# A two-image group norm, pair mix and blur: the first wave transposed as loaded, statistics by products, a reordered tail

## Chip, cores and metric

The kernel runs on one core of a Trainium2 chip. The metric is the device time of one execution in microseconds (us). Below, PE is TensorE, DVE is VectorE, ACT is ScalarE, POOL is GpSimd and SP is the engine that issues the transfers.

## What is computed

The input x has shape (2, 64, 64, 64): two images, 64 channels, 64 rows, 64 columns, all in fp32.

```
h  = gn(x)                      # group norm, 32 groups of 2 channels, eps 1e-5
a  = h @ Wa + ba ; b = h @ Wb + bb ; g = sigmoid(h @ Wg + bg)     # last axis, 64 x 64
x1 = x + (g * einsum('bijk,bikl->bijl', a, b)) @ Wo + bo
y  = gn(x1)
out = x1 + depthwise_conv(y, filt, stride 2, input dilated by 2, 4 x 4 filter)
```

Stride 2 over an input dilated by 2 leaves four taps of the filter that meet data: the element itself, its right neighbour, the one below, and the one below and right.

## The kernel before

A wave is 16 channels of both images; there are 4. A partition holds eight rows of one channel (partition = 8 x channel + row block), so a tile of one image and wave is 128 x 512. The statistics of a group lie over 16 partitions. DVE makes means and variances of each partition (`x_part`, `aggregate`), PE multiplies them by a mask `average` (`stat_product`, step 0), DVE forms the squared deviations (`deviation`), PE averages them (`stat_product`, step 1), DVE adds up the variance (`variance`), and POOL raises it to the power -0.5 (`inverse_root`). `nmu` (minus the mean) and `rstd` then are one value per partition and image, and `gn` = (x + nmu) * rstd is made by DVE for wave 0 and by POOL (`normalise`) for waves 1 to 3. Statistics of x come in three jobs (wave 0, wave 1, waves 2 and 3), those of x1 in one per wave.

PE transposes `gn` (`transposes`), so that the last axis lies over partitions, and the result `rt` is copied out of PSUM by ACT (`transposed_out`), for the second half of wave 0 by DVE. A wave is worked in two units of 8 channel images: `product_a`, `product_b`, `product_g` and `product_ab` on PE, with `a_out` and `gate_out` on ACT and `b_out` and `z_out` on DVE between them. `product_o` and `x1_out` end a wave. The blur follows two units behind: `x1_part`, statistics, `halo` on PE (the row of the next block), `halo_out` on ACT (that row, the column beside the block, and the mean's term), `filter_coefs` and `filter_base` on POOL, `filter_product` and `filter_base1` on ACT, `filter_right` on DVE and `add_products` on POOL. `add_bo` on POOL makes x + bo for all waves. `diag` holds four diagonal matrices with which PE applies the taps to one image of the last wave; DVE applies them to the other (`last_tap`).

Every engine has its own list of instructions, written out by hand in the functions at the end, and runs it in order. Semaphores join them. The first products are `idle_products` on zeros, which compute nothing. SP's list is: x of wave 0 (two transfers), the masks (`average` and `ident`), x of wave 1, the other parameters, x of waves 2 and 3, then eight stores, in the order of waves and images. The instructions between the start and the first `product_a` (line 617 is its product) and the list after the last unit are the two places that the change touches most.

Of the kernel before, what the change touches and what calls it, by code (L numbers as in the profile page):

```python
# [7 lines left out]
WAVES = 4  # L8
ROWS = 8
# [31 lines left out]
def preact_pair_mix_blur(nc, x, params, out):  # L41
# [6 lines left out]
    LAST = WAVES - 1  # L48
# [6 lines left out]
    with ctx:  # L55
# [13 lines left out]
        MASKS = ends[2]  # L69
# [5 lines left out]
        gn = sb("gn", [128, WAVES, ROWS, 2, D])  # L75
        xb = sb("xb", [128, WAVES, 2, ROWS, D])
# [23 lines left out]
        half = sb("half", [128, 4])  # L100
# [17 lines left out]
        masks_in, params_in = sem("masks_in"), sem("params_in")  # L118
# [4 lines left out]
        to_stat, stat_done, veps_ready = sem("to_stat"), sem("stat_done"), sem("veps_ready")  # L123
        minus_ready = sem("minus_ready")
        rstd_done, gn0_ready, gn_ready, xb_ready = sem("rstd_done"), sem("gn0_ready"), sem("gn_ready"), sem("xb_ready")
        t_done, rt_ready, rt0_dve = sem("t_done"), sem("rt_ready"), sem("rt0_dve")
# [21 lines left out]
        def nth(job, step):  # L148
            return 2 * job + step + 1

# [29 lines left out]
        def _(sp):  # L180
# [27 lines left out]
        def _(pool):  # L208
# [53 lines left out]
            inverse_root(0)  # L262
            pool.wait_ge(params_in, 16)
            pool.wait_ge(gn0_ready, 2)
# [5 lines left out]
            add_bo(2)  # L270
            inverse_root(2)
# [4 lines left out]
            pool.wait_ge(taps_ready, 1)  # L276
            for k in range(4):
                last = nc.gpsimd.tensor_scalar(diag[:, k, :], ident, taps[:, LAST, k:k + 1], 0.0, ALU.mult, ALU.add)
            last.then_inc(diag_ready, 1)
# [16 lines left out]
        def _(act):  # L296
# [20 lines left out]
            def halo_out(w):  # L317
# [3 lines left out]
                act.wait_ge(minus_ready, X1JOB + w + 1)  # L321
# [23 lines left out]
            transposed_out(0, 0)  # L345
            act.wait_ge(params_in, 16)
            for b in range(2):
                last = nc.scalar.activation(terms[:, :, b, 0:4].rearrange("p w (a b) -> p w a b", b=2),
                                            ftap[:, :, 1:4:2, 1:4:2], ACT.Copy)
            last.then_inc(taps_ready, 1)  # L350
            for g in range(UNITS):
                w, n = divmod(g, 2)
                if n == 0:
                    a_out(g)
                    if w >= 2:
                        halo_out(w - 2)
# [3 lines left out]
                else:  # L360
# [10 lines left out]
                    if w >= 2:  # L371
# [11 lines left out]
            act.wait_ge(nt_ready, WAVES)  # L383
            act.wait_ge(add_done, 2 * LAST - 2)
# [8 lines left out]
        def _(dve):  # L393
# [33 lines left out]

            def variance(job):
                n = columns(job)
                dve.wait_ge(stat_done, nth(job, 1))  # L430
                nc.vector.scalar_tensor_tensor(job_of(veps, job), ps_s[:, SQUARES:SQUARES + n], EPS, both_of(job)[:, 1, :],  # L431
                                               ALU.add, ALU.subtract).then_inc(veps_ready, 1)
# [55 lines left out]
            dve.wait_ge(minus_ready, 1)  # L488
            for n in range(2):
                for b in range(2):  # L490
                    last = nc.vector.tensor_scalar(gn[:, 0, 4 * n:4 * n + 4, b, :], xs[:, 0, b, 4 * n:4 * n + 4, :],
                                                   nmu[:, 0, 0, b:b + 1], rstd[:, 0, 0, b:b + 1], ALU.add, ALU.mult)
                last.then_inc(gn0_ready, 1)
            link(x_part(1, 1))
            dve.wait_ge(t_done, 2)
            for n in range(2):
                nc.vector.tensor_copy(rows_of(rt[:, 0, :], 1)[:, 8 * n:8 * n + 8],
                                      by_image(ps_ot[:, 1, :])[:, 8 * n:8 * n + 8]).then_inc(rt0_dve, 1)
            aggregate(1)
            x_part(2, 0)  # L500

            for g in range(UNITS):
                w, n = divmod(g, 2)
                if g == 0:
                    deviation(1)
                    b_out(0)
                    variance(1)
                    z_out(0)
                elif g == 1:
                    x_part(2, 1)  # L510
                    b_out(1)
                    x_part(3, 0)
# [16 lines left out]
                else:  # L529
                    b_out(g)  # L530
                    x1_part(w - 1, 0)
                    if w == LAST:
                        z_out(g)
                    x1_part(w - 1, 1)
# [33 lines left out]
        def _(pe):  # L568
# [4 lines left out]
            def stat_product(job, step):  # L573
                n = columns(job)
                pe.wait_ge(to_stat, nth(job, step))
                if step == 0:
                    if job >= 1:
                        pe.wait_ge(veps_ready, job)
                    nc.tensor.matmul(ps_s[:, MEANS:MEANS + 16].rearrange("p (s n) -> p s n", s=2)[:, :, 0:n], average,
                                     job_of(mv, job).rearrange("p n s -> p s n"), start=True,  # L580
                                     stop=True).then_inc(stat_done, 1)
                else:
                    pe.wait_ge(minus_ready, job + 1)
                    nc.tensor.matmul(ps_s[:, SQUARES:SQUARES + n], average, job_of(square, job), start=True,
                                     stop=True).then_inc(stat_done, 1)

            def transposes(w, n):
                if w == 0:
                    pe.wait_ge(gn0_ready, n + 1)
                else:  # L590
                    pe.wait_ge(gn_ready, w)
                    if w >= 2:
                        pe.wait_ge(x1_ready, 2 * w - 3 + n)
                for r in range(4):

                    last = nc.tensor.matmul(  # L596
                        ps_ot[:, n, 128 * r:128 * r + 128].rearrange("p (x t q) -> p t x q", t=2, q=8),
                        gn[:, w, 4 * n + r, :, :].rearrange("p b d -> p (b d)"),
                        ident.rearrange("p (t x q) -> p t x q", t=2, q=8), start=True, stop=True, is_transpose=True)
                last.then_inc(t_done, 1)  # L600
# [7 lines left out]
            def product_a(g):  # L608
                w = g // 2
                if g < 2:  # L610
                    pe.wait_ge(rt0_dve, g + 1)
                pe.wait_ge(rt_ready, 2 * w + 1)
# [46 lines left out]
            def product_o(w):  # L659
                pe.wait_ge(zt_ready, 2 * w + 2)  # L660
                if w == LAST:
                    pe.wait_ge(x1_ready, 2 * LAST)
                else:
                    pe.wait_ge(rt_ready, 2 * w + 3)
# [10 lines left out]
            def halo(w):  # L675

                pe.wait_ge(x1_ready, 2 * w + 2)
                pe.wait_ge(to_stat, nth(X1JOB + w, 0))
# [12 lines left out]
            idle_products(10)  # L691
            pe.wait_ge(masks_in, 16)
            stat_product(0, 0)
            idle_products(2)
            stat_product(0, 1)
            idle_products(7)
            transposes(0, 0)
            transposes(0, 1)
            idle_products(4)
            pe.wait_ge(params_in, 16)  # L700

            for g in range(UNITS):
                w, n = divmod(g, 2)
                if g == 0:
                    product_a(g)
                    stat_product(1, 0)
# [61 lines left out]
```

## Time and profile before

| | us |
|---|---|
| median of 2 runs (62.13 to 62.74) | 62.44 |
| the profiled execution's own time | 62.47 |
| its span | 60.6 |

The profile shows one execution. Its span is 1.87 us shorter than the device time of the same execution; what lies around it is in no row. The chain of waits is the work that ended last, followed back step by step; a timeline lists an engine's instructions with start and busy time. A row with "x8" merges eight instructions: its second number is the time from the first one's start to the last one's end (or their busy time in a group). One fp32 product of PE without transpose mode leaves two records, one in transpose mode leaves one.

### The profile page before, as it was taken

The numbers are of one execution on the slowest core, as the hardware profiler recorded it, in microseconds if no ns is written. First come the engines' busy times: TensorE is split into PE (matmuls) and PEld (weight loads), VectorE is DVE, ScalarE is ACT, GpSimd is POOL, SyncE is SP. The second block draws the span as 40 slices with busy tenths as digits, with TensorE's granted clock in tenths as the row PEclk, the third lists the DMA queues.
The fourth block names the chain that finished last, engine by engine and source line by source line (L and its number), as shares of the span: only waits on it lengthen the run. The fifth ranks groups of instructions, "written<-read, shape, count | busy, mean of one in ns | idle before, by whom it ended". The sixth has DMA issues, their size and how long they took to land.

```text
span 60.6 us, 2458 instructions
## 1 busy us (share of the span) xinstructions
PE 48.0 (79%) x1038; PEld 36.7 (61%) x1038; DVE 41.7 (69%) x111; ACT 29.4 (48%) x56; POOL 37.6 (62%) x51
## 2 busy tenths in 40 slices
PE   3999989998979957979999966989989895791000
PEld 3999868764756945757977735965577753420000
DVE  1074588857886592587588995589899964999700
ACT  5400005424584043766159999258892708990000
POOL 1000308539999599995470966984974986699400
PEclk9999999999999999999999999999999999999997
DMA  0899994000000000000000004031004013000494
GB/s 0 216 288 315 349 365 176 0 11 0 0 11 0 0 11 0 0 0 16 0 0 11 0 0 173 11 142 42 0 5 173 11 43 130 0 5 0 173 354 165
DMA packets 2603, 4.84 MB, mean 80 GB/s; under 512 B 288, under 2 KB 416, under 8 KB 2592
## 3 DMA queue, kind: packets, MB, share of 16 engines
q1 hardware_dynamic: 2592, 4.69, 22.5%
q8 instruction: 8, 0.13, 0.9%
q14 instruction: 3, 0.02, 0.1%
HBM read 2.59 MB, written 2.10 MB: 77 GB/s over the span
## 4 chain that ended last, share of the span: by engine, by line
PE 34%; DVE 15%; POOL 14%; ACT 9%; issue 8%; DVEq 2%; ACTq 0%; POOLq 0%
PE ps_ot L596 6%; PE ps_ag L617 6%; PE ps_ab L629 6%; POOL gn L240 5%; POOL rstd L218 4%; PE ps_ag L641 4%; PE ps_ot L669 4%; ACT gate L315 3%; POOL y L253 3%; DVE ps_ab L476 3%; DVE y L461 2%; DVE bsb L438 2%; DVEq L55 2%; DVE part L407 2%; ACT rt L302 2%
## 5 line engine op out<-in xcount | busy, mean ns | idle before, releaser
L253 POOL TENSOR_TENSOR y<-y,prod 128x512 f32<-128x512 f32 x11 | 14.0, 1274 | 4.9 <-DVE y L461 4.6
L218 POOL TENSOR_TENSOR rstd<-veps,half 128x2 f32<-128x2 f32 (+1 forms) x7 | 5.3, 756 | 11.1 <-DVE veps L431 11.1
L571 PE MATMUL ps_ab<-zeros 128*128 128x128 f32 x54 | 9.2, 334 | 1.0 <-DVE zeros L479 1.0
L247 POOL TENSOR_TENSOR xb<-xs,par 128x512 f32<-128x512 f32 x8 | 8.5, 1094 | 1.6 <-issue 1.6
L315 ACT ACTIVATE gate<-ps_ag,par 128x512 f32<-128x512 f32 x8 | 5.5, 687 | 7.4 <-PE ps_ag L641 7.3
L571 PEld LDWEIGHTS ps_ab<-zeros 128*128 128x128 f32 x54 | 8.4, 243 | 1.0 <-DVE zeros L479 1.0
L302 ACT ACTIVATE rt<-ps_ot 128x512 f32<-128x512 f32 x7 | 4.1, 595 | 9.5 <-PE ps_ot L596 9.5
L342 ACT ACTIVATE prod<-x,coef 128x512 f32<-128x512 f32 x11 | 7.6, 715 | 2.0 <-POOL coef L230 2.0
L308 ACT ACTIVATE at<-ps_ag,par 128x512 f32<-128x512 f32 x8 | 5.5, 688 | 4.2 <-PE ps_ag L617 4.1
L438 DVE TENSOR_TENSOR bsb<-ps_ab,par 128x512 f32<-128x512 f32 x8 | 5.5, 692 | 2.4 <-PE ps_ab L629 2.3
L403 DVE BATCH_NORM_STATS2 part<-xs 128x6 f32<-128x512 f32 x8 | 5.4, 684 | 2.4 <-DMA xs<-x 2.4
L617 PE MATMUL ps_ag<-rt,par 64*64 64x256 f32 x64 | 5.3, 399 | 1.8 <-ACT gate L315 1.8
L447 DVE TENSOR_TENSOR zt<-ps_ab,gate 128x512 f32<-128x512 f32 x8 | 5.5, 685 | 1.7 <-ACT gate L315 1.1
L653 PEld LDWEIGHTS ps_ab<-at,bsb 64*64 64x64 f32 x256 | 5.4, 134 | 1.9 <-issue 1.0
L596 PE MATMUL ps_ot<-par,gn 128*128 128x128 f32 x32 | 5.0, 285 | 1.4 <-POOL gn L240 1.0
L454 DVE TENSOR_TENSOR x<-ps_ot,xb 128x512 f32<-128x512 f32 x8 | 5.2, 686 | 1.0 <-PE ps_ot L669 1.0
L653 PE MATMUL ps_ab<-at,bsb 64*64 64x64 f32 x256 | 5.8, 221 | 0.2 <-DVE bsb L438 0.2
L629 PEld LDWEIGHTS ps_ab<-par,rt 64*64 64x64 f32 x256 | 4.6, 134 | 1.5 <-DVE zt L447 0.9
L629 PE MATMUL ps_ab<-par,rt 64*64 64x64 f32 x256 | 5.5, 223 | 0.0
L641 PE MATMUL ps_ag<-rt,par 64*64 64x256 f32 x64 | 5.2, 392 | 0.1
L407 DVE BATCH_NORM_STATS2 part<-x 128x6 f32<-128x512 f32 x8 | 5.2, 681 | 0.0
L669 PE MATMUL ps_ot<-par,zt 64*64 64x64 f32 x256 | 4.6, 221 | 0.2 <-DVE zt L447 0.2
(59 smaller groups left out, 71.1 us busy)
## 6 DMA issues: line engine op xcount, KB each, us to landing
xs<-x SPq DMA_DIRECT2D x8, 256.0 KB, 4.5
out<-y SPq DMA_DIRECT2D x8, 256.0 KB, 2.0
par<-params SPq DMA_DIRECT2D x1, 353.0 KB, 4.6
par<-params SPq DMA_DIRECT2D x1, 128.0 KB, 3.1
```

The costliest lines, as they stand in the source:

```text
L218: nc.gpsimd.tensor_tensor(job_of(rstd, job), job_of(veps, job), half[:, 0:columns(job)], ALU.pow).then_inc(rstd_done, 1)
L247: nc.gpsimd.tensor_tensor(xb[:, w, b, :, :], xs[:, w, b, :, :], bo.broadcast_to([128, ROWS, D]), ALU.add).then_inc(xb_ready, 1)
L253: return nc.gpsimd.tensor_tensor(y[:, w, b, :, :], y[:, w, b, :, :], prod[:, n % 2, k, :, :], ALU.add)
L315: nc.scalar.activation(gate[:, g % 2, :, :], ps_ag[:, :, 256:512], ACT.Sigmoid, bias=bcol[:, 1:2]).then_inc(gate_ready, 1)
L342: nc.scalar.activation(prod[:, n % 2, k, :, :], x1[:, w, b, 1:ROWS + 1, k:D + k], ACT.Copy, scale=coef[:, w, b, k + 2:k + 3]).then_inc(pro ...
L571: nc.tensor.matmul(bank[:, 0:128], zeros[:], zeros[:], start=True, stop=True)
L596: last = nc.tensor.matmul(ps_ot[:, n, 128 * r:128 * r + 128].rearrange("p (x t q) -> p t x q", t=2, q=8), gn[:, w, 4 * n + r, :, :].rearra ...
L617: last = nc.tensor.matmul(ps_ag[64 * t:64 * t + 64, b, 0:256].rearrange("p (c j) -> p c j", c=CH), W_A[64 * b:64 * b + 64, :], unit_images ...
L629: last = nc.tensor.matmul(ps_ab[64 * t:64 * t + 64, b, 256 + 64 * c:320 + 64 * c], unit_images(g, b, t)[:, c].rearrange("p r q -> p (r q)" ...
L641: last = nc.tensor.matmul(ps_ag[m:m + 64, t, 256:512].rearrange("p (r c q) -> p c r q", r=ROWS, q=8), W_G[64 * b:64 * b + 64, :], unit_ima ...
L653: last = nc.tensor.matmul(ps_ab[m:m + 64, t, 0:256].rearrange("p (r c q) -> p c r q", r=ROWS, q=8)[:, c], bsb[k, g % 2, b, c, :], at[k, g ...
L669: last = nc.tensor.matmul(ps_ot[64 * t:64 * t + 64, h ^ t, 64 * r:64 * r + 64], zt[64 * h:64 * h + 64, w, 128 * r + 64 * t:128 * r + 64 * ...
```

## The change

Wave 0 is no longer normalised before it is transposed. The mask `ident` comes by a transfer of its own, behind x of wave 0's first image, and `average` behind the second's. PE transposes x of wave 0 as loaded (`raw_transposes`: image 0 in transpose mode, image 1 as an ordinary product with the same mask, since its output lies at partitions 64 up). Because the data then have a channel per column, the statistics are needed along columns: `image_product` multiplies the per-partition means, variances and squared deviations, broadcast to 64 columns, by a strided `average`, which gives 16 values on all partitions. DVE subtracts the means in PSUM (`centre`, four pieces), POOL raises 16 values per partition instead of 2 to the power -0.5, and DVE multiplies them in while it copies out (`scaled_out`, four pieces). ACT's and DVE's copies of wave 0's transposes, its `gn` and its `minus` go.

Wave 1's statistics move from DVE to ACT: two copies with an accumulated sum, then two squares with an accumulated sum. Its first `stat_product` goes ahead of the first unit and its second stays behind `product_b(0)`.

Behind that: `variance(1)` ahead of `b_out(0)`, `x_part` one place earlier, `diag` on POOL ahead of `inverse_root(2)` instead of behind `add_bo(3)`, ACT's two copies of taps behind the first `a_out`, and DVE's `x1_part` of wave 0 ahead of `b_out(3)`. In the tail `halo_out` is split into `halo_row` and `mean_column`, the last wave's `mean_column` goes ahead of ACT's `filter_product(2, 0, 0)`, and on DVE `last_tap(1)` and `variance` go ahead of `filter_right(2, 0)`.

```diff
@@ sync
             load(0, 0)
+            sp.dma_start(par[:, IDENT:MASKS], params[:, IDENT:MASKS]).then_inc(ident_in, 16)
             load(0, 1)
-            sp.dma_start(par[:, 0:MASKS], params[:, 0:MASKS]).then_inc(masks_in, 16)
+            sp.dma_start(par[:, 0:IDENT], params[:, 0:IDENT]).then_inc(masks_in, 16)
@@ gpsimd
-            inverse_root(0)
+            pool.wait_ge(veps_ready, 1)
+            nc.gpsimd.tensor_tensor(rstd_image[:], veps_image[:], half[:], ALU.pow).then_inc(rstd_done, 1)
             pool.wait_ge(params_in, 16)
-            pool.wait_ge(gn0_ready, 2)
             add_bo(0)
             inverse_root(1)
             pool.wait_ge(rstd_done, 2)
             normalise(1)
             add_bo(1)
             add_bo(2)
+            pool.wait_ge(taps_ready, 1)
+            for k in range(4):
+                last = nc.gpsimd.tensor_scalar(diag[:, k, :], ident, taps[:, LAST, k:k + 1], 0.0, ALU.mult, ALU.add)
+            last.then_inc(diag_ready, 1)
             inverse_root(2)
@@ scalar
-            transposed_out(0, 0)
+            for b in range(2):
+                act.wait_ge(xs_in[1][b], 16)
+                last = nc.scalar.activation(prod[:, 0, b, :, :], xs[:, 1, b, :, :], ACT.Copy, accum_out=sums[:, b:b + 1])
+            last.then_inc(sums_ready, 1)
+            act.wait_ge(stat_done, nth(1, 0))
+            nc.scalar.activation(nmu[:, 0, 1, :], ps_s[:, MEANS:MEANS + 2], ACT.Copy, scale=-1.0 / (ROWS * D)).then_inc(minus_ready, 1)
+            act.wait_ge(minus_ready, 1)
+            for b in range(2):
+                last = nc.scalar.activation(prod[:, 1, b, :, :], xs[:, 1, b, :, :], ACT.Square, bias=nmu[:, 0, 1, b:b + 1],
+                                            accum_out=squares[:, b:b + 1])
+            last.then_inc(squares_ready, 1)
@@ scalar, tail
-            halo_out(LAST - 1)
+            halo_row(LAST - 1)
+            mean_column(LAST - 1)
...
+            mean_column(LAST)
             filter_product(LAST - 1, 0, 0)
+            halo_row(LAST)
             filter_product(LAST - 1, 0, 1)
-            halo_out(LAST)
@@ vector
+            def centre(u, n):
+                dve.wait_ge(t_done, n + 1)
+                bank = by_image(ps_ot[:, n, :])[:, 8 * u:8 * u + 8].rearrange("p i r q -> p r i q")
+                nc.vector.tensor_tensor(bank, bank, images(mu_image, u), ALU.subtract).then_inc(centred, 1)
...
             aggregate(0)
-            deviation(0)
-            variance(0)
-            x_part(1, 0)
+            dve.wait_ge(stat_done, nth(0, 0))
...
+            dve.wait_ge(images_done, 1)
+            nc.vector.tensor_copy(image_stats[:], ps_f[:, 16:48]).then_inc(mu_ready, 1)
+            dve.wait_ge(mu_ready, 1)
+            centre(0, 0)
+            dve.wait_ge(stat_done, nth(0, 1))
+            nc.vector.scalar_tensor_tensor(veps_image[:], ps_ag[:, 0, 0:16], EPS, image_stats[:, 16:32],
+                                           ALU.add, ALU.add).then_inc(veps_ready, 1)
+            centre(0, 1)
+            centre(1, 0)
             dve.wait_ge(rstd_done, 1)
...
+            for n in range(2):
+                last = scaled_out(0, n)
+            last.then_inc(rt0_ready, 1)
+            centre(1, 1)
+            for n in range(2):
+                last = scaled_out(1, n)
+            last.then_inc(rt0_ready, 1)
             x_part(2, 0)
@@ vector, tail
             deviation(job)
-            filter_right(LAST - 1, 0)
-            variance(job)
             dve.wait_ge(last_base, 1)
             dve.wait_ge(pad_ready, WAVES)
             last_tap(1)
+            variance(job)
+            filter_right(LAST - 1, 0)
             dve.wait_ge(halo_ready, WAVES)
@@ tensor
+            def image_product(out, column):
+                for b in range(2):
+                    last = nc.tensor.matmul(
+                        out[64 * b:64 * b + 64], column[:, b:b + 1].broadcast_to([128, D]),
+                        average.rearrange("p (t u c q) -> p u c t q", t=2, u=2, q=8)[:, :, :, :, 0], start=True, stop=True)
+                return last
+            def raw_transposes(b, n):
+                pe.wait_ge(xs_in[0][b], 16)
+                for r in range(4):
+                    last = nc.tensor.matmul(columns_of(n, r)[64 * b:64 * b + 64], xs[:, 0, b, 4 * n + r, :], by_t,
+                                            start=True, stop=True, is_transpose=(b == 0))
...
-            idle_products(10)
+            idle_products(5)
+            pe.wait_ge(ident_in, 16)
+            raw_transposes(0, 0)
+            raw_transposes(0, 1)
+            raw_transposes(1, 0)
             pe.wait_ge(masks_in, 16)
-            stat_product(0, 0)
-            idle_products(2)
-            stat_product(0, 1)
-            idle_products(7)
-            transposes(0, 0)
-            transposes(0, 1)
-            idle_products(4)
+            image_statistics(0)
+            raw_transposes(1, 1)
+            image_statistics(1)
+            pe.wait_ge(mu_ready, 1)
+            stat_product(1, 0)
+            idle_products(5)
             pe.wait_ge(params_in, 16)
```

## Rows read from the trace of the kernel before

**Rows 1.** The page: busy time by engine, and the granted clock.

```profile
PE 48.0 (79%) x1038; PEld 36.7 (61%) x1038; DVE 41.7 (69%) x111; ACT 29.4 (48%) x56; POOL 37.6 (62%) x51
PEclk9999999999999999999999999999999999999997
```

**Rows 2.** The chain of waits, 10.7 to 24 us: start, us, what.

```profile
10.72 0.59 PE ps_ag L617 x8
...
11.63 0.67 PE ps_ab L629 x32
...
13.97 1.53 POOL gn L240 x2
...
20.38 1.03 POOL rstd L218
...
23.08 0.66 PE ps_ot L596 x4
```

**Rows 3.** Timeline of PE, 1 to 11 us: start, us, line, work [idle before].

```profile
1.03 4.51 PE L571 MATMUL ps_ab<-zeros 128*128 128x128 f32 x20 [1.03 <-DVE zeros L479]
5.38 0.28 PE L579 MATMUL ps_s<-mv,par 128*128 128x4 f32 x2
...
6.24 0.38 PE L584 MATMUL ps_s<-square,par 128*128 128x2 f32 x2
6.49 1.81 PE L571 MATMUL ps_ab<-zeros 128*128 128x128 f32 x14
...
10.65 0.66 PE L617 MATMUL ps_ag<-rt,par 64*64 64x256 f32 x8
```

**Rows 4.** Timeline of DVE, 3 to 10.7 us.

```profile
3.33 1.39 DVE L403 BATCH_NORM_STATS2 part<-xs 128x6 f32<-128x512 f32 x2 [2.35 <-DMA xs<-x]
4.76 0.25 DVE L413 BATCH_NORM_AGGREGATE mv<-part 128x2 f32<-128x6 f32 x2
...
6.66 0.16 DVE L431 SCALAR_TENSOR_TENSOR veps<-ps_s,minus 128x2 f32<-128x2 f32 x1 [0.48 <-PE ps_s L584]
...
7.73 1.38 DVE L491 TENSOR_SCALAR gn<-xs,minus,rstd 128x256 f32<-128x256 f32 x4 [0.31 <-POOL rstd L218]
...
9.93 0.76 DVE L497 COPY rt<-ps_ot 128x256 f32<-128x256 f32 x2 [0.21 <-PE ps_ot L596]
```

**Rows 5.** POOL's groups by form, whole span: busy, mean ns of one.

```profile
L218 POOL TENSOR_TENSOR rstd<-veps,half 128x2 f32<-128x2 f32 x6 | 4.3, 712 | 10.4 <-DVE veps L431 10.4
L278 POOL TENSOR_SCALAR diag<-par,terms 128x128 f32<-128x128 f32 x4 | 1.4, 374 | 0.0
L218 POOL TENSOR_TENSOR rstd<-veps,half 128x4 f32<-128x4 f32 x1 | 1.0, 1019 | 0.7 <-DVE veps L431 0.7
L225 POOL TENSOR_TENSOR coef<-terms,rstd 128x10 f32<-128x10 f32 x4 | 0.8, 204 | 0.3
```

**Rows 6.** Timeline of POOL, 15 to 20 us, then its tail.

```profile
15.46 4.25 POOL L247 TENSOR_TENSOR xb<-xs,par 128x512 f32<-128x512 f32 x4
...
50.30 0.77 POOL L235 TENSOR_SCALAR y<-x,coef 128x512 f32<-128x512 f32 x1
...
52.95 3.84 POOL L253 TENSOR_TENSOR y<-y,prod 128x512 f32<-128x512 f32 x3
```

**Rows 7.** Timeline of DVE in the tail, 50 to 53.5 us.

```profile
51.10 0.75 DVE L461 SCALAR_TENSOR_TENSOR y<-x,coef,y 128x512 f32<-128x512 f32 x1 [0.74 <-POOL y L235]
...
51.95 1.55 DVE L476 SCALAR_TENSOR_TENSOR ps_ab<-x,terms,ps_ab 128x512 f32<-128x512 f32 x2
```

**Rows 8.** The page's transfer of the masks: KB, us to landing.

```profile
par<-params SPq DMA_DIRECT2D x1, 128.0 KB, 3.1
```

**Rows 9.** ACT's group of filter products on the page.

```profile
L342 ACT ACTIVATE prod<-x,coef 128x512 f32<-128x512 f32 x11 | 7.6, 715 | 2.0 <-POOL coef L230 2.0
```

**Rows 10.** PE's products on zeros alone, 7.5 to 8.5 us: busy, mean ns.

```profile
L571 PE MATMUL ps_ab<-zeros 128*128 128x128 f32 x8 | 1.1, 275 | 0.0
```

**Rows 11.** The same products, 1 to 5.3 us.

```profile
L571 PE MATMUL ps_ab<-zeros 128*128 128x128 f32 x20 | 4.5, 421 | 1.0 <-DVE zeros L479 1.0
```

More of the change, by code:

```diff
@@ L75, in preact_pair_mix_blur @@
         gn = sb("gn", [128, WAVES, ROWS, 2, D])
+        image_stats = sb("image_stats", [128, 32])
+        mu_image = image_stats[:, 0:16]
+        veps_image = sb("veps_image", [128, 16])
+        rstd_image = sb("rstd_image", [128, 16])
+        sums = sb("sums", [128, 2])
+        squares = sb("squares", [128, 2])
         xb = sb("xb", [128, WAVES, 2, ROWS, D])
@@ L99, in preact_pair_mix_blur @@
         diag = sb("diag", [128, 4, 128])
-        half = sb("half", [128, 4])
+        half = sb("half", [128, 16])
         warm = sb("warm", [128, 1])
@@ L149, in nth, with given @@
             return 2 * job + step + 1
+        def given(job, step):
+            return 2 * (job - 1 if job > 1 else job) + step + 1
         def job_of(tile, job):
@@ L275, in _ @@
             add_bo(3)
[L276 to L279, printed above, removed]
             filter_coefs(0)
@@ L354, in _ @@
                     a_out(g)
+                    if g == 0:
+                        for b in range(2):
+                            last = nc.scalar.activation(terms[:, :, b, 0:4].rearrange("p w (a b) -> p w a b", b=2),
+                                                        ftap[:, :, 1:4:2, 1:4:2], ACT.Copy)
+                        last.then_inc(taps_ready, 1)
                     if w >= 2:
-                        halo_out(w - 2)
+                        halo_row(w - 2)
+                        mean_column(w - 2)
                     gate_out(g)
@@ new lines, in image_product, with image_statistics @@
+            def image_product(out, column):
+                for b in range(2):
+                    last = nc.tensor.matmul(
+                        out[64 * b:64 * b + 64], column[:, b:b + 1].broadcast_to([128, D]),
+                        average.rearrange("p (t u c q) -> p u c t q", t=2, u=2, q=8)[:, :, :, :, 0], start=True, stop=True)
+                return last
+            def image_statistics(step):
+                pe.wait_ge(to_stat, step + 1)
+                if step == 0:
+                    nc.tensor.matmul(ps_s[:, MEANS:MEANS + 2], average, job_of(mv, 0)[:, :, 0], start=True,
@@ L581, in stat_product @@
                                      stop=True).then_inc(stat_done, 1)
-                else:
-                    pe.wait_ge(minus_ready, job + 1)
-                    nc.tensor.matmul(ps_s[:, SQUARES:SQUARES + n], average, job_of(square, job), start=True,
-                                     stop=True).then_inc(stat_done, 1)
-            def transposes(w, n):
[L588 to L593, printed above, removed]
+                    for s in range(2):
+                        last = image_product(ps_f[:, 16 + 16 * s:32 + 16 * s], mv[:, 0, 0, :, s])
@@ L594, in transposes @@
+            def transposes(w, n):
+                pe.wait_ge(gn_ready, w)
+                if w >= 2:
+                    pe.wait_ge(x1_ready, 2 * w - 3 + n)
                 for r in range(4):
[L596 to L599, printed above, removed]
+                    last = nc.tensor.matmul(columns_of(n, r), gn[:, w, 4 * n + r, :, :].rearrange("p b d -> p (b d)"), by_t,
+                                            start=True, stop=True, is_transpose=True)
```

104 lines of the change are left out of this document (68 added, 36 removed).

## Prediction, made before the changed kernel ran

> **What bounds the kernel now.** I read the page first, for busy shares and the granted clock, then the chain of waits, then the timelines of PE, DVE and POOL where the change works: the start up to the first `product_a`, the stretch up to wave 2's transposes, and the tail. The page [rows 1] says that no engine is the bound by itself: PE is busy 79% of the span, POOL 62%. The chain [rows 2] says what is. From the first `product_a` it goes through unit 0's products to POOL's root and `gn` of wave 1, on to `product_a` of unit 2, again to POOL's root and `gn` of waves 2 and 3, and to wave 2's transposes at 23.08. So three things set the end: the time T0 at which unit 0 starts, here 10.65 [rows 3]; POOL's list behind it; and the tail. Between them the chain is rigid: what T0 loses is lost at the end.
>
> Before T0 the chain is serial: x landed and its statistics from 3.33, variance done at 6.82, root, `gn` from 7.73 [rows 4], transposes, copies out from 9.93 [rows 4], T0.
>
> **Start, new order, on PE.** `ident` is SP's second issue, at about 1.1. The masks of 128 KB took 3.1 us to land [rows 8]; half of that data with less ahead of it I put at 2.5 us (2.0 to 3.1), so at 3.6. The first image's 8 raw transposes follow the 5 idle products. PE's pace is then the matter. 20 records on zeros took 4.51 us with 421 ns for one [rows 3, 11], (4.51 - 0.42)/19 = 0.215 us from start to start; 14 later ones took 1.81 with 275 ns [rows 3, 10], 0.118. The granted clock reads full throughout [rows 1], but these two paces are those of its two levels, 1.2 and 2.4 GHz: PE reached the higher one a little after 5 us, having worked on zeros since 1.03. In the new order I first assume the same moment. 8 x 0.215 = 1.7: PE is through at 5.3. `raw_transposes(1, 0)` is 4 ordinary products, 8 records, 8 x 0.118 = 0.95: 6.25. Only then may the statistics go, whose means are there since about 5.1, as before (5.0, [rows 4]); they are late by what stands ahead of them in PE's queue. The first one's result takes 0.28 [rows 3]: 6.55. Four `image_product` multiplications are 8 records with half the columns of weights; between the 0.02 per record that small products of line 629 reach (0.67 for 32, [rows 2]) and half of 0.28 to 0.38 per pair [rows 3] I take 0.08: 0.65, so 7.2. `raw_transposes(1, 1)` is another 0.95, to 8.0; `image_statistics(1)`, 4 records, is a pair of 0.38 and a little: 8.45. DVE's three small operations, its copy of 32 columns and its first `centre` lie in 6.6 to 7.9, beside PE. `veps_image` takes 0.16: 8.65, against 6.82 before, although no engine has more than 2 us of new work; 1.9 us of it is image 1's transposes ahead of and between the statistics.
>
> **Start, POOL and DVE.** The root costs 712 ns for 2 columns and 1019 for 4 [rows 5]: 154 ns for each column more. The other POOL operations don't do that: 10 columns multiplied cost 204 ns [rows 5]. No row has 16 columns. By the slope it is 0.712 + 14 x 0.154 = 2.86 us; if all were one pass, the 0.71 of two columns; if four columns were the unit, 0.20 + 4 x 0.82 = 3.5. I take 2.86, since both rows lie on it, and keep 0.7 and 3.5. It starts 0.15 behind its input, as now (6.82 to 6.97): 8.8 to 11.65. DVE has done three `centre` by 9.35 (256 columns each; four such operations take 1.38 and two copies 0.76, [rows 4]) and then waits. `scaled_out(0, 0)` and `(0, 1)` are two of these, 0.76: T0 is 12.45. That is +1.8. `centre(1, 1)` and the rest for unit 1 are three more, 1.1 us, done 2 us before unit 1 asks. What DVE lost (three passes of `x_part(1)` and `aggregate(1)`) was beside PE already.
>
> ACT's four passes over wave 1, 4 x 0.715 [rows 9] and something for the accumulated sum, cost nothing: sums between about 5.2 and 6.7, squares between 9.1 and 10.6, needed at T0 + 1.3. The cover is ACT's idle time before `a_out`; without it each 0.1 us would delay `variance(1)`, `b_out(0)` behind it on DVE, and POOL. The taps' copies go into ACT's wait for `product_g(0)`.
>
> **POOL behind T0.** `product_a` 0.59, `product_b` 0.67, `stat_product(1, 1)` 0.38 and `veps` 0.16 [rows 2 to 4]: about T0 + 1.85; root from T0 + 2.0, 0.71 [rows 5], `gn` 1.53 [rows 2] with their gaps: T0 + 4.35. This is 0.5 earlier against T0 than now (15.5), since the pair of `stat_product(1, 0)` has left and `variance(1)` no longer stands behind `b_out(0)`. But then `add_bo(1)` and `(2)` are 4.25 [rows 6], and now `diag`, 4 x 374 ns less overlaps = 1.42 [rows 5]: T0 + 10.0. The root of waves 2 and 3 starts at T0 + 10.05; now it starts at 20.38 [rows 2], T0 + 9.73, and waits for DVE there, having only 0.7 us of idle time ahead of it [rows 5]. +0.3. Behind this root stand `normalise(2)` and wave 2's transposes, for which PE waits. Where `diag` stood before, POOL had idle time behind it: the roots of two columns waited 10.4 us in all for `veps` [rows 5]. So nothing comes back. The bounds are 0 (if `veps` of that job gets late too) and 0.6. DVE's `x1_part` ahead of `b_out(3)`: it fills idle time and nothing waits for its product before PE comes by; 0.
>
> **Tail.** Now POOL's last chain is base `y` to 51.07, DVE's `filter_right(2, 0)` from 51.10, `veps` behind it to about 51.9, the root of 0.71, three additions from 52.95 to 56.79 [rows 5 to 7]. The last three stores stand in SP's order behind POOL's last addition or next to it, and move with it. The new list does `last_tap(1)` (half of 1.55, [rows 7]) in the 0.74 us in which DVE waited for POOL, from about 50.4, if `mean_column(3)` is done, 0.4 us of ACT ahead of `filter_product(2, 0, 0)`. `veps` is then there at about 51.3, the root runs from 51.35 and the additions from 52.35: -0.6. DVE's own last `y` moves by -0.7, so it doesn't take over. Bounds: 0, if ACT's product is late by as much, and -0.75.
>
> **Sum.** +1.8 + 0.3 - 0.6 = +1.5 us on the profiled execution's 62.47 us (span 60.6 and 1.87 around it): 64.0 us. The median of the runs shown is 62.44, so nothing is corrected.
>
> **Rivals.** *The root does not scale with columns.* For it speaks that a multiplication over 10 columns costs no more than one over 2; against it the two rows of the root itself. Then it ends at 9.55, T0 is 10.35, and the sum is -0.3 + 0.3 - 0.6 = -0.6: 61.9 us, not slower. It decides from a root of 2.86 - 1.5 = 1.36 us down. The Trainium skill (GPSIMD Engine Reference, 3.1) gives about 2.6 cycles per element for an operation with two inputs; 14 columns more would be an estimated 30 ns and the root 0.74 us, which is this case. The trace disagrees, with 307 ns for two columns.
>
> *PE stays at the lower clock.* The zeros end at 3.3 now instead of 5.4, a short wait follows, and then transposes, which no row shows at the lower level. If the higher level is reached only once the ordinary products of image 1 have run for a while, and I take 8.6 for it, `raw_transposes(1, 0)` costs 1.72 instead of 0.95, the image products some 0.3 more, and `raw_transposes(1, 1)` a part of its 0.78: `veps_image` at 9.95, +1.3, 65.3 us. The Trainium skill (TensorE: Matmul & The Clock Gate, Part 4) says that transpose mode doesn't count as busy for the clock in the same way, which is this rival; the trace can't tell, its transposes run amid products at the higher level. A further fall in the wait before T0, where PE has from about 10.2 to 12.45 nothing to do, would double unit 0's first products, +1.3 again.
>
> *The start is hidden.* If PE's small products overlap more than I take and the root is around 2 us, the change is +0.5 or so: 63.0.
>
> **Chances.** 42% for the forecast (64.0, its own range 63.3 to 64.6), 27% for the low clock (64.8 to 66.6), 15% for the root that does not scale (61.0 to 62.3), 16% for the milder start (62.3 to 63.3). 61.7 to 65.6 leaves out the end of the first rival and the double fall of the clock, 2 in 10 together. About 2% is what a measurement of this kernel can tell from no change: over 63.7 are two thirds of the forecast and all of the low clock, 56%; under 61.2 is a part of the root's case, 10%; the rest is 34%.
>
> **What the profile after would show.** The root of 128x16 at 2.9 us, with DVE idle before `scaled_out` for over 2 us, and the first `product_a` at 12.4; right. A root under 1.4, or `product_a` before 11, is wrong and brings the first rival. `veps_image` near 8.6 tells the clock stayed as before; near 10, with raw products 0.2 us apart, the second. POOL without idle time ahead of wave 2's root shows the `diag` term; The additions of the tail start 1.88 us after POOL's base now (51.07 to 52.95); 1.3 would show the tail's. If ACT loads a table between squares and gate, `gate_out(0)` is late and the sum lacks a term.

## The result and the profile after

| | before | changed |
|---|---|---|
| median, us | 62.77 (10 runs) | 65.45 (11 runs) |
| ratio to before | | 1.041, 95% interval 1.037 to 1.046 |
| profiled execution: time / span | 62.47 / 60.6 | 65.23 / 63.3 |

The ratios leave out disturbed executions, so a ratio need not equal the quotient of two medians. The changed kernel is 4.1% slower. 64.0 us was forecast, 1.5 us above before, and 2.7 came.

The timeline of PE in the changed kernel, against [rows 3]. L633 are the products on zeros, L688 the raw transposes, L670 and L662 the statistics, L718 is `product_a`:

```profile
1.03 2.50 PE L633 MATMUL ps_ab<-zeros 128*128 128x128 f32 x10 [1.03 <-DVE zeros L531]
3.68 3.08 PE L688 MATMUL ps_ot<-par,xs 128*64 128x128 f32 x16
6.69 0.38 PE L670 MATMUL ps_s<-mv,par 128*128 128x2 f32 x2
...
12.63 1.13 PE L718 MATMUL ps_ag<-rt,par 64*64 64x256 f32 x8 [2.60 <-DVE rt L471]
13.46 1.15 PE L730 MATMUL ps_ab<-par,rt 64*64 64x64 f32 x32
```

The first `product_a` starts at 12.63 instead of 10.65, 12.45 forecast. PE had nothing to do for 2.60 us before it, and then eight records take 1.13 us that took 0.66 [rows 3].

The same kernel's timelines of DVE and POOL, against [rows 4 to 6]:

```profile
8.44 0.18 DVE L546 SCALAR_TENSOR_TENSOR veps_image<-ps_ag,image_stats 128x16 f32<-128x16 f32 x1 [0.32 <-PE ps_ag L662]
...
11.72 0.76 DVE L471 TENSOR_TENSOR rt<-ps_ot,rstd_image 128x256 f32<-128x256 f32 x2 [2.44 <-POOL rstd_image L277]
```

```profile
8.77 2.93 POOL L277 TENSOR_TENSOR rstd_image<-veps_image,half 128x16 f32<-128x16 f32 x1 [7.94 <-DVE veps_image L546]
...
15.40 0.71 POOL L232 TENSOR_TENSOR rstd<-veps,half 128x2 f32<-128x2 f32 x1 [1.60 <-DVE veps L480]
...
21.93 1.42 POOL L287 TENSOR_SCALAR diag<-par,terms 128x128 f32<-128x128 f32 x4
23.32 1.02 POOL L232 TENSOR_TENSOR rstd<-veps,half 128x4 f32<-128x4 f32 x1
```

The root of 16 columns takes 2.93 us, 2.86 forecast. DVE waits 2.44 us for it. The root of waves 2 and 3 starts 23.32 - 12.63 = 10.69 us behind the first `product_a`; before it was 9.73, and 10.05 was forecast.

By stretches, the columns being the stretch, its length, then busy us and instructions of PE, PEld, DVE, ACT and POOL, and behind them the granted clock:

```profile
10.00:12.00 2.00, 0.02 (x1) 0.00 (x0) 0.28 (x1) 0.56 (x2) 2.00 (x2) 1.00 0.21 81
12.00:14.00 2.00, 1.37 (x29) 1.20 (x33) 2.00 (x6) 0.13 (x1) 1.80 (x2) 0.67 0.03 8
14.00:16.00 2.00, 2.00 (x33) 1.22 (x26) 0.91 (x4) 0.79 (x3) 0.60 (x1) 0.50 0.00 0
16.00:18.00 2.00, 1.67 (x60) 1.10 (x60) 1.54 (x3) 0.88 (x2) 1.90 (x4) 0.98 0.00 0
```

After a stretch with one record of PE the granted clock falls from 1.00 to 0.50, from 2.4 to 1.2 GHz. Read in steps of half a microsecond, it falls at about 12.7, when `product_a` has just begun, and is back at about 16: unit 0 runs some 3.4 us at the low level.

The tail, POOL first and then DVE, against [rows 6, 7]:

```profile
53.31 0.77 POOL L249 TENSOR_SCALAR y<-x,coef 128x512 f32<-128x512 f32 x1
54.44 1.14 POOL L232 TENSOR_TENSOR rstd<-veps,half 128x2 f32<-128x2 f32 x1 [0.36 <-DVE veps L483]
55.66 0.20 POOL L239 TENSOR_TENSOR coef<-terms,rstd 128x10 f32<-128x10 f32 x1
55.83 3.84 POOL L267 TENSOR_TENSOR y<-y,prod 128x512 f32<-128x512 f32 x3
```

```profile
53.41 0.76 DVE L528 SCALAR_TENSOR_TENSOR ps_ab<-x,terms,ps_ab 128x512 f32<-128x512 f32 x1
54.20 0.16 DVE L483 SCALAR_TENSOR_TENSOR veps<-ps_s,minus 128x2 f32<-128x2 f32 x1
54.28 0.75 DVE L513 SCALAR_TENSOR_TENSOR y<-x,coef,y 128x512 f32<-128x512 f32 x1
```

The new order works as written: `last_tap(1)` fills DVE's wait, `veps` is there early. But the last root takes 1.14 us, where one of two columns takes 0.71 [rows 5], and the additions start 1.75 us behind POOL's base instead of 1.88; 1.3 was forecast. In the kernel before, the last root ran beside DVE's taps on PSUM [rows 7]:

```profile
52.01 0.70 POOL L218 TENSOR_TENSOR rstd<-veps,half 128x2 f32<-128x2 f32 x1 [0.94 <-DVE veps L431]
```

So the profiled span's +2.7 us are: +1.98 up to `product_a`, +0.96 from there to the root of waves 2 and 3, +0.07 up to POOL's base in the tail (ends at 54.08, before 51.07), -0.13 to the additions and -0.2 in what follows.

### The profile page after: what moved, and what is told of

The parts are those of the page before. It is cut to its first block, busy times and chain, and to the rows that moved or that the text cites. A ratio compares the mean times of both kernels' runs of the same rounds, so it can differ in the third digit from the quotient of the medians.

```text
span 63.3 us, 2461 instructions
## 1 busy us (share of the span) xinstructions
PE 48.0 (76%) x1038; PEld 36.0 (57%) x1038; DVE 40.6 (64%) x105; ACT 31.8 (50%) x64; POOL 40.1 (63%) x51
## 4 chain that ended last, share of the span: by engine, by line
POOL 37%; PE 32%; DVE 8%; issue 8%; DMA 4%; POOLq 2%; ACT 1%; SPq 1%; DVEq 0%
POOL y L267 11%; POOL xb L261 7%; PE ps_ot L688 6%; POOL rstd L232 6%; PE ps_ab L730 5%; POOL gn L254 5%; PE ps_ag L718 5%; POOL rstd_image L277 5%; DMA par<-params 4%; PE ps_ot L770 3%; PE ps_ot L698 3%; PE ps_ag L742 2%; DVE y L513 2%; POOL diag L287 2%; PE ps_ab L754 2%
## 5 line engine op out<-in xcount | busy, mean ns | idle before, releaser
L718 PE MATMUL ps_ag<-rt,par 64*64 64x256 f32 x64 | 5.8, 430 | 4.2 <-DVE rt L471 2.6
L277 POOL TENSOR_TENSOR rstd_image<-veps_image,half 128x16 f32<-128x16 f32 x1 | 2.9, 2927 | 7.9 <-DVE veps_image L546 7.9
L435 DVE BATCH_NORM_STATS2 part<-xs 128x6 f32<-128x512 f32 x6 | 4.1, 688 | 3.7 <-DMA xs<-x 3.7
L730 PEld LDWEIGHTS ps_ab<-par,rt 64*64 64x64 f32 x256 | 5.3, 145 | 2.0 <-DVE zt L499 1.5
L730 PE MATMUL ps_ab<-par,rt 64*64 64x64 f32 x256 | 6.0, 234 | 0.2 <-DVE zt L499 0.2
L633 PE MATMUL ps_ab<-zeros 128*128 128x128 f32 x28 | 5.0, 339 | 1.0 <-DVE zeros L531 1.0
L742 PE MATMUL ps_ag<-rt,par 64*64 64x256 f32 x64 | 5.6, 424 | 0.0
L633 PEld LDWEIGHTS ps_ab<-zeros 128*128 128x128 f32 x28 | 4.4, 241 | 1.0 <-DVE zeros L531 1.0
L718 PEld LDWEIGHTS ps_ag<-rt,par 64*64 64x64 f32 x64 | 1.9, 138 | 5.2 <-issue 5.2
```

Of the source, the lines that this page charges most:

```text
L277: nc.gpsimd.tensor_tensor(rstd_image[:], veps_image[:], half[:], ALU.pow).then_inc(rstd_done, 1)
L633: nc.tensor.matmul(bank[:, 0:128], zeros[:], zeros[:], start=True, stop=True)
L718: last = nc.tensor.matmul(ps_ag[64 * t:64 * t + 64, b, 0:256].rearrange("p (c j) -> p c j", c=CH), W_A[64 * b:64 * b + 64, :], unit_images ...
L730: last = nc.tensor.matmul(ps_ab[64 * t:64 * t + 64, b, 256 + 64 * c:320 + 64 * c], unit_images(g, b, t)[:, c].rearrange("p r q -> p (r q)" ...
L742: last = nc.tensor.matmul(ps_ag[m:m + 64, t, 256:512].rearrange("p (r c q) -> p c r q", r=ROWS, q=8), W_G[64 * b:64 * b + 64, :], unit_ima ...
```

## Experiments

Each was timed beside the kernel before on the same chip. "T0" is the start of the first `product_a`. T0 and the distance behind it are of one profiled execution each; the medians and the ratio are of all of them.

| run | median (before beside it) | ratio, 95% | T0 | root of waves 2, 3 behind T0 |
|---|---|---|---|---|
| changed, again | 65.54 (63.10) | 1.037, 1.030 to 1.045 | 12.19 | 11.06 |
| e1_fill | 65.09 (62.85) | 1.040, 1.031 to 1.048 | 13.41 | 9.60 |
| e11_fill, the same | 64.46 (63.10) | 1.018, 1.011 to 1.026 | 12.27 | 9.61 |
| e4_fill_diag | 64.72 (62.85) | 1.029, 1.019 to 1.039 | 11.96 | 9.40 |
| e2_root2 | 62.20 (62.85) | 0.990, 0.985 to 0.995 | 11.33 | 9.61 |
| e3_split | 63.54 (63.10) | 0.996, 0.991 to 1.000 | 11.23 | 9.88 |
| e8_root_product | 62.25 (63.10) | 0.977, 0.971 to 0.984 | 11.38 | 9.40 |
| e5_before_tail | 62.83 (62.85) | 0.999, 0.994 to 1.004 | 10.91 | 9.72 |
| e6_before_tap3, one execution | 62.26 (63.10) | none | 10.58 | 9.72 |
| e9_wave1_tail | 62.42 (63.10) | 0.989, 0.985 to 0.993 | 11.35 | 9.39 |

**The wait and the clock: e1_fill, and again as e11_fill beside the changed kernel.**

```diff
             stat_product(1, 0)
-            idle_products(5)
+            idle_products(15)
```

> The changed kernel with 15 instead of 5 products on zeros behind the first stat_product of wave 1, so that TensorE works through the wait for the root and stops just before the first product_a. Theory (the 2.6 us without work let the granted clock fall to 0.50 for unit 0): the granted clock stays at 1.00, the first product_a starts at 12.6 as in the changed kernel, unit 0's products take half as long, the root of wave 1 starts 2.0 instead of 2.8 us behind the first product_a, and the time is 0.7 to 0.9 us below the changed kernel's. Rival (POOL's list sets the pace behind the first product_a and covers the slow products): no change within 0.2 us. Second rival (the products on zeros run past 12.6 and hold up product_a): slower.

> e1_fill again, beside the changed kernel on the same chip, since e1_fill's interval was too wide. Its profile had the root of waves 2 and 3 9.6 us behind the first product_a against 10.7, 1.1 us less, but a first product_a at 13.4 instead of 12.6, because TensorE's clock rose only after the first 16 raw transposes were through. Theory (the idle wait's clock costs 0.8 to 1.1 us, and the moment of the rise differs from execution to execution and evens out): 0.7 to 1.1 us below e10_after, 1.2 to 1.7% of the time. Rival (more products on zeros delay the rise or the root in every execution): within 0.4 us of it.

> The changed kernel itself once more, for a comparison with e11_fill on the same chip. 4% above the kernel before. The granted clock is at 0.50 from the first product_a for about 3.4 us in every execution if the idle wait decides; if it falls in some executions only, the mean clocks of the runs scatter between 0.95 and 0.98.

With work up to 12 us the granted clock stays at 1.00; this is e11_fill by stretches:

```profile
12.00:14.00 2.00, 1.65 (x46) 1.46 (x50) 1.97 (x7) 0.92 (x3) 1.45 (x3) 1.00 0.05 10
14.00:16.00 2.00, 1.79 (x48) 0.82 (x40) 1.63 (x3) 0.69 (x1) 1.90 (x3) 1.00 0.00 0
```

and this the changed kernel's second profile, e10_after, where the low level lasts from about 11.2 to 18.0, 6.8 us and twice as long as the 3.4 expected:

```profile
10.00:12.00 2.00, 0.00 (x0) 0.00 (x0) 0.72 (x3) 0.03 (x1) 2.00 (x2) 0.81 0.06 24
...
14.00:16.00 2.00, 2.00 (x31) 1.21 (x27) 1.28 (x3) 0.54 (x4) 0.94 (x2) 0.50 0.00 0
16.00:18.00 2.00, 2.00 (x50) 1.27 (x47) 1.20 (x3) 0.67 (x2) 2.00 (x3) 0.50 0.00 0
```

The first `product_a` and the root of waves 2 and 3, e10_after and then e11_fill:

```profile
12.19 1.13 PE L718 MATMUL ps_ag<-rt,par 64*64 64x256 f32 x8 [2.69 <-DVE rt L471]
23.25 1.02 POOL L232 TENSOR_TENSOR rstd<-veps,half 128x4 f32<-128x4 f32 x1 [0.37 <-DVE veps L483]
```

```profile
12.27 0.66 PE L718 MATMUL ps_ag<-rt,par 64*64 64x256 f32 x8 [0.46 <-DVE rt L471]
21.88 1.02 POOL L232 TENSOR_TENSOR rstd<-veps,half 128x4 f32<-128x4 f32 x1
```

The fall is in both profiles of the changed kernel and in neither of e1_fill and e11_fill. The mean granted clocks of e10_after's six executions are 0.91 to 0.92 and of e11_fill's 0.966 to 0.988. Those of the result's twelve were of two kinds, 0.950 to 0.954 (five, the profiled one with the short fall among them) and 0.911 to 0.924 (seven). That the second kind had the long fall, as e10_after's profiled one with 0.912, is likely, but no profile of them shows it.

The distance from T0 to the root is 9.60 and 9.61 with the work on zeros, 10.69 behind the short fall and 11.06 behind the long one. So by the profiles the fall costs 1.1 us or 1.45. Wave 1's root shows it first: it starts 1.7 us behind T0 in e1_fill and e11_fill and 2.77 in both profiles of the changed kernel. By time, e11_fill is 65.54 - 64.46 = 1.1 us below the changed kernel beside it; the two intervals of the ratios leave an estimated 0.5 to 1.9 us. e1_fill, the same kernel, did not show it: its ratio is 1.040 against the changed kernel's 1.041, and its interval does not meet e11_fill's. Its profile has the 1.1 us behind T0, but a T0 0.8 us later than the changed kernel's, which its theory had left out. Whether T0 was late in its other three executions too was not seen, so that the time falls by the whole 1.1 us rests on one of two runs. The rival on POOL had predicted no change, which the distances refute; the second rival, that the zeros hold up `product_a`, is refuted by PE's idle 0.46 us in front of it.

Why T0 moves is in the raw transposes, here the 16 records of e4_fill_diag and of e1_fill, from PE's timelines:

```profile
3.59 2.45 PE L688 MATMUL ps_ot<-par,xs 128*64 128x128 f32 x16
```

```profile
3.74 3.80 PE L688 MATMUL ps_ot<-par,xs 128*64 128x128 f32 x16 [0.20 <-DMA par<-params]
```

In the first, records take 273 ns from about 4.3 on, in the second some 420 to about 7.4: the higher level came 3 us later, in the same instructions. In the kernel before it was about 5.2, with e5_before_tail 6.3 and with e9_wave1_tail 7.2, but there only small products of statistics stand in that time; in the new order 16 records do, and 2.45 or 3.80 us of them are ahead of the statistics. The changed kernel's own 3.08 lay between. What sets the moment stays open.

**The root: e2_root2.**

```diff
+            nc.gpsimd.memset(rstd_image[:, 2:16], 1.0)
...
-            nc.gpsimd.tensor_tensor(rstd_image[:], veps_image[:], half[:], ALU.pow)
+            nc.gpsimd.tensor_tensor(rstd_image[:, 0:2], veps_image[:, 0:2], half[:, 0:2], ALU.pow)
```

> The changed kernel with the root taken of 2 of the 16 columns; the other 14 are set to 1.0 at the start, so the output is not the reference's. Theory (the 16-column root is on the path, 2.93 us against 0.71, and the long wait it makes also costs the clock): the first product_a moves 2.2 us ahead to about 10.4, the wait on TensorE falls to some 0.4 us and the granted clock stays at 1.00, which gives 0.6 to 0.9 us more; in all 2.7 to 3.1 us below the changed kernel, level with the kernel before or up to 0.5 us under it. Rival (transposing the data as loaded is itself what costs, by the small products and the added transfer): 1 us or less below the changed kernel.

3.2 us below the changed kernel by the ratios and 1% under the kernel before, a little more than expected, although this profile had the late clock (T0 11.33, 10.4 expected; `veps_image` came 0.9 us later than in the changed kernel). The rival that transposing first is the loss falls: with the root at 0.72 us, nothing is left of the loss. It is no gain either: e9_wave1_tail below, which does not transpose first, stands at 0.989 beside this 0.990. POOL, e2_root2:

```profile
9.68 0.72 POOL L278 TENSOR_TENSOR rstd_image<-veps_image,half 128x2 f32<-128x2 f32 x1 [8.80 <-DVE veps_image L547]
```

**Splitting the root: e3_split.** `diag` stands behind `add_bo(3)` too, and DVE waits for the second half ahead of `scaled_out(1, 0)`.

```diff
-            nc.gpsimd.tensor_tensor(rstd_image[:], veps_image[:], half[:], ALU.pow).then_inc(rstd_done, 1)
+            nc.gpsimd.tensor_tensor(rstd_image[:, 0:8], veps_image[:, 0:8], half[:, 0:8], ALU.pow).then_inc(rstd_done, 1)
+            nc.gpsimd.tensor_tensor(rstd_image[:, 8:16], veps_image[:, 8:16], half[:, 8:16], ALU.pow).then_inc(rstd_rest, 1)
...
-            add_bo(0)
             inverse_root(1)
...
             normalise(1)
+            add_bo(0)
             add_bo(1)
-            add_bo(2)
...
             inverse_root(2)
...
             normalise(2)
             normalise(3)
+            add_bo(2)
             add_bo(3)
...
-            idle_products(5)
+            idle_products(10)
```

> The changed kernel with the root of 16 columns split into two of 8, so that unit 0's scaled_out waits for the first alone; products on zeros up to the end of the wait (10 instead of 5); and POOL's list with add_bo(0) behind normalise(1), add_bo(2) and diag behind normalise(3). Theory (the root's slope of 154 ns per column is on the path and POOL's list is the next bound): each root takes 0.71 + 6 x 0.154 = 1.64 us, the first product_a starts 2.9 instead of 4.2 us behind veps_image, the granted clock stays at 1.00, and POOL's root of waves 2 and 3 starts 9.4 us behind the first product_a as in e4_fill_diag, against 10.7 in the changed kernel: 2.2 to 2.8 us below the changed kernel, within 1% of the kernel before. Rival (a root has a fixed part beyond the 0.4 us of the slope, or its halves take as long as the whole): above 64 us.

POOL, e3_split:

```profile
8.63 1.66 POOL L278 TENSOR_TENSOR rstd_image<-veps_image,half 128x8 f32<-128x8 f32 x1 [7.81 <-DVE veps_image L548]
10.26 1.64 POOL L279 TENSOR_TENSOR rstd_image<-veps_image,half 128x8 f32<-128x8 f32 x1
```

1.64 was worked out for 8 columns, and 1.66 and 1.64 came. With 0.71, 1.02, 1.65 and 2.93 us for 2, 4, 8 and 16 columns the root is linear, some 0.16 us for each. T0 came 2.9 us behind `veps_image`, as expected; the time is level with the kernel before, inside what was expected. The root of waves 2 and 3 was late by 0.5 against what was expected, since the second half's `scaled_out` stands ahead of `variance(1)` and `b_out(0)` on DVE and waited 0.51 us.

**`diag`: e4_fill_diag.** e1_fill, with `diag` behind `add_bo(3)`.

> e1_fill with diag put back behind add_bo(3). Theory (diag's 1.42 us keep POOL busy past the moment at which the variance of waves 2 and 3 is there, once unit 0 is quick): POOL waits for that variance, its root starts 0.3 to 0.6 us earlier than in e1_fill, and the time is lower by as much. Rival (POOL has slack there, as it nearly has in the changed kernel, where the variance came at 23.1 and the root began at 23.3): within 0.1 us of e1_fill.

The distance to the root is 9.40 instead of 9.60, 0.2 us, under the bound of the expectation, and POOL waits for `veps` again:

```profile
21.36 1.02 POOL L232 TENSOR_TENSOR rstd<-veps,half 128x4 f32<-128x4 f32 x1 [1.15 <-DVE veps L483]
```

The medians are 0.4 us apart with overlapping intervals, and T0 differs by 1.45 us between the two profiles, so the times decide nothing here; the distance does. In the changed kernel itself `veps` came at 22.93 + 0.17 = 23.10 and the root at 23.32, about 0.1 us behind what would be its due: the slow unit 0 hid nearly all of this term. In e10_after, with the longer fall, POOL waited 0.37 us for `veps` with `diag` in front of it, and all of it was hidden.

**The tail: e5_before_tail and e6_before_tap3.** The kernel before with DVE's and ACT's new tail. DVE's list in e5_before_tail is below; in e6_before_tap3 the line `last_tap(3)` stands ahead of `filter_right(LAST - 1, 0)` too:

```diff
-            filter_right(LAST - 1, 0)
-            variance(job)
...
             last_tap(1)
+            variance(job)
+            filter_right(LAST - 1, 0)
...
             last_tap(3)
```

> The kernel before with the new tail alone: halo_out split, the last mean_column ahead of filter_product(2,0,0), last_tap(1) and variance ahead of filter_right(2,0). Theory A (the last root runs beside filter_right, both of whose tensor inputs lie in SBUF, and takes 1.14 instead of 0.71 us, as in the changed kernel): 0.1 to 0.2 us faster, the additions start 1.75 us behind the end of POOL's base. Theory B (the 1.14 us was chance): the root takes 0.71, the additions start 1.3 us behind, 0.5 to 0.6 us faster.

> The kernel before with the new tail, but last_tap(3) too stands ahead of filter_right(2,0), so that DVE works on a PSUM tile while POOL takes the last root. If filter_right with its two SBUF inputs is what stretches that root to 1.15 us, it takes 0.70 to 0.75 here and the next POOL operation that runs beside filter_right gets longer or waits; if the place in the list or ACT's work did it, the root stays at 1.15. The time is about that of the new tail, since filter_right comes 0.8 us later: the first of the last additions waits for it.

e5 is level with before (a gain of 0.1 to 0.2 us, as theory A has it, is too small to tell) and its root takes 1.15 us again; the additions start 1.77 us behind the base:

```profile
52.01 1.15 POOL L218 TENSOR_TENSOR rstd<-veps,half 128x2 f32<-128x2 f32 x1 [0.39 <-DVE veps L438]
```

In e6, one execution, POOL first and then DVE:

```profile
51.36 0.70 POOL L218 TENSOR_TENSOR rstd<-veps,half 128x2 f32<-128x2 f32 x1 [0.36 <-DVE veps L438]
52.14 0.67 POOL L225 TENSOR_TENSOR coef<-terms,rstd 128x10 f32<-128x10 f32 x1
52.83 3.84 POOL L253 TENSOR_TENSOR y<-y,prod 128x512 f32<-128x512 f32 x3
```

```profile
51.20 0.75 DVE L483 SCALAR_TENSOR_TENSOR ps_ab<-x,terms,ps_ab 128x512 f32<-128x512 f32 x1
51.99 0.75 DVE L468 SCALAR_TENSOR_TENSOR y<-x,coef,y 128x512 f32<-128x512 f32 x1
```

Beside the tap, whose sum lies in PSUM, the root takes 0.70. The multiplication of 10 columns, else 0.20 us [rows 5], takes 0.67 beside `filter_right`, whose tensors lie all in SBUF. The stretching goes with that instruction, not with the root, and the additions start 1.84 us behind the base: it moves and is not saved. The Trainium skill (GPSIMD Engine Reference, Key points) says that GPSIMD shares its SBUF interfaces with VectorE and contends with instructions that have two SBUF inputs; the trace agrees, with 0.44 and 0.47 us.

**Wave 1's statistics alone: e9_wave1_tail.** The kernel before with that part and the new tail.

> The kernel before with wave 1's statistics on ACT (the new way, its first product ahead of wave 0's transposes), variance(1) ahead of b_out(0), x_part one place earlier, and the new tail; wave 0 is left as before. Theory (the part on wave 1 is a gain by itself, since it takes a pair of products and DVE's chain out of unit 0): root of waves 2 and 3 9.4 instead of 9.73 us behind the first product_a, 0.3 to 0.5 us below the kernel before. Rival (ACT is late: its sums end near 8 and its squares run into the first a_out): the first product_a or a_out is late, level or slower.

1.1% under the kernel before, 0.7 us where 0.3 to 0.5 was expected, and the root at T0 + 9.39 as expected. With no gain to be seen from the tail by itself (e5), this is mostly the part on wave 1. T0 was 11.35 in its profile, with the late clock, 0.7 us later than in the profile of before, and yet both spans are 60.6: the 0.7 us were made good behind T0, 0.34 of them by the root of waves 2 and 3.

**A version that beats both: e8_root_product.** The root is taken per partition and then spread by a product. The second step of wave 0's statistics also goes ahead of `raw_transposes(1, 1)`, and 4 products on zeros stand behind the new product.

```diff
-            nc.gpsimd.tensor_tensor(rstd_image[:], veps_image[:], half[:], ALU.pow).then_inc(rstd_done, 1)
+            nc.gpsimd.tensor_tensor(job_of(rstd, 0), job_of(veps, 0), half[:, 0:2], ALU.pow).then_inc(rstd_done, 1)
...
+            pe.wait_ge(rstd_done, 1)
+            image_product(ps_ag[:, 0, 0:16], rstd[:, 0, 0, :]).then_inc(root_image, 1)
+            idle_products(4)
```

> The changed kernel with the root taken per partition as in the kernel before (2 columns, 0.71 us), and only its result spread to 16 columns by one more image_product behind raw_transposes(1, 1); image_product of the mean squares and of the squared deviations falls away; diag is back behind add_bo(3). Theory (all that made the new start slow was the 16-column root and the idle wait behind it): first product_a between 10.4 and 11.2, by when the clock rises; clock at 1.00 through unit 0; root of waves 2 and 3 at 9.4 us behind it; 0.2 to 0.8 us below the kernel before. Rival (transposing first puts 1.9 us of products and a late second image ahead of the statistics, and that alone is a loss): first product_a after 11.4, level with or above the kernel before.

The ratio is 0.977; by the medians of all executions, 62.25 us against 63.10, it is 1.3% under. DVE's list, e8_root_product:

```profile
8.71 0.16 DVE L549 SCALAR_TENSOR_TENSOR veps<-ps_s,minus 128x2 f32<-128x2 f32 x1
...
10.27 0.17 DVE L554 COPY rstd_image<-ps_ag 128x16 f32<-128x16 f32 x1
10.48 0.76 DVE L472 TENSOR_TENSOR rt<-ps_ot,rstd_image 128x256 f32<-128x256 f32 x2
```

From `veps` to the scaling it is now 1.8 us instead of 3.3. T0 was 11.38 in the profiled execution, the slowest of the six, with the late clock, above the upper end of what was expected; the gain over the kernel before is larger than T0 and the distance of that profile explain, so how the gain divides is not settled. Most of it need not come from transposing first: e9_wave1_tail has 0.989 without it, and what e8_root_product has beyond that, 0.7 us by an estimate from the two ratios, rests on few executions and on intervals that lie just apart.

## Why the prediction was right and wrong

- *PE up to the statistics.* Right: `ident` at 3.63 (3.6), first statistics product at 6.69 (6.25), `veps_image` started at 8.44 and done at 8.62 (8.65). That it agrees to 0.03 is luck: the first statistics product was 0.44 us late, because the higher level came nearer to 6 than to 5 us, and the products behind it took 0.47 less than estimated. The sum also has a slip, 7.2 + 0.95 being 8.15 and not 8.0.
- *The root.* Right: 2.93 (2.86). The price per column from two rows held to 16. The rival's estimate of 0.74, from the figure of the Trainium skill (GPSIMD Engine Reference, 3.1), disagrees with the trace and with e3_split's 1.64 and 1.66.
- *T0.* 12.63 (12.45), +1.98 (+1.8).
- *What failed: "POOL behind T0", where each of unit 0's products was taken from rows at the high clock.* The text named a fall of the clock in the wait before T0, and gave it a place only in a corner of the second rival. The wait of 2.3 us followed from the forecast's own numbers, so its consequence belonged in the sum. The term was put at +0.3 and measured +0.96: 9.73 before, less 0.34 for wave 1's earlier statistics (e9_wave1_tail), 0.2 more for `diag` (e1_fill against e4_fill_diag), 1.09 more for the fall (against e1_fill), together 10.7. Without the fall the term would have been -0.13: the parts taken from the rows were about 0.4 too dear, for the most part because wave 1's root comes at T0 + 1.7 with the clock up and not at T0 + 2.0, and this hid part of the miss.
- *`diag`.* +0.3 forecast; 0.2 by e4_fill_diag with a quick unit 0, 0.1 in the changed kernel.
- *The tail.* -0.6 forecast for three terms, of which the order and the earlier `veps` came as written. This is the second step that failed: the root was priced at 0.71, from rows in which DVE does something else beside it, and it takes 1.14 beside `filter_right`. The gain up to the additions is 0.13 us, and e5_before_tail shows none clear of noise.
- *The second rival.* Its 65.3 us is the number nearest to the 65.45 that came, but by another path: `veps_image` was done at 8.62 and not at 9.95, and what cost was the fall that this rival names last. Its part before T0 is real in some executions: e1_fill, e2_root2 and e8_root_product had the low level through all 16 raw records. That it comes from transposes not counting for the clock (the Trainium skill, TensorE: Matmul & The Clock Gate, Part 4) is not shown: in e4_fill_diag the level rose in the middle of them, and in e9_wave1_tail, which had run none by then, it came as late as 7.2.
- *DVE's and ACT's covers* held: ACT's sums ended at 8.3, later than the 6.7 forecast, its squares at 10.6 as forecast, and `variance(1)` waited for PE alone.

By the terms of the sum, the measured ones against the forecast's: up to T0 1.98 against 1.8; behind it 0.96 against 0.3; from there on -0.24 against -0.6. That makes 2.7 against 1.5.

## What to carry to other kernels

When a change makes an engine wait longer, price the wait twice: as the delay itself, and as what TensorE's clock does behind it. Work on zeros up to the end of the wait held nothing up here (PE was still idle for 0.46 us before T0) and took 1.1 us or more out of the stretch behind it. Statistics should be spread over columns after the costly operation, not before: an operation priced by the column (GpSimd's power, 0.16 us each) is then paid for 2 and not for 16, as in e8_root_product. And a POOL operation moved beside another DVE instruction has to be priced beside that one.

## What was not expected of the hardware

- Two of GpSimd's small operations, a root of 2 columns and a product of 10, lose 0.44 and 0.47 us beside one DVE instruction of 0.75 us with all its tensors in SBUF; beside the same operation on a PSUM tile the root loses nothing.
- The moment at which TensorE's higher level comes differed from about 4.3 to about 7.4 us between executions that issue the same first products. The row of the granted clock read 1.00 all that time: the mean of a record, 421 or 273 ns, told it.
- The second image of wave 0 came late, with the 64 KB of `ident` now issued ahead of it: DVE's second `x_part` started at 5.35 us, in the other profiles with this order at 4.6 to 5.7; before the change it started right behind the first, by 4.0. No run took that transfer away again, so that it is the cause is not shown. It cost nothing here, since PE was still at the raw transposes; in e2_root2 PE waited 0.15 us for it.
